# Routing a mixture-of-experts FFN: tokens scattered to expert-sorted slots instead of every expert for every token

**Profiler page.** One profiled execution on the slowest core, in us unless ns is written; L12 is line 12 of the kernel. 1 busy time (PEld: TensorE's weight loads), 2 busy tenths in 40 slices (PEclk: granted clock), 3 DMA queues, 4 the chain that ended last, 5 costly groups with the idle time before them and its releaser, 6 DMA issues.

```text
span 2227.3 us, 35203 instructions
## 1 busy us (share of the span) xinstructions
PE 1897.9 (85%) x12508; PEld 1268.5 (57%) x12508; DVE 1538.0 (69%) x3622; ACT 909.8 (41%) x2081; POOL 559.7 (25%) x681
## 2 busy tenths in 40 slices
PE   6888889999998587888878777777899999987897
PEld 2444435565555466776757555454677677665444
DVE  8888854454434899999984688874556666665557
ACT  2666651111111266566654455423344344433331
POOL 3222200000000233333323545211123233323330
PEclk8999999999999699899998899979999999999879
DMA  4543212000000433333302353207200000000966
GB/s 100 143 121 63 61 26 81 1 0 1 0 1 3 93 76 77 71 77 72 77 28 66 92 159 103 66 1 233 81 16 32 22 14 3 1 1 3 296 201 276
DMA packets 159965, 157.91 MB, mean 71 GB/s; under 512 B 84120, under 2 KB 138656, under 8 KB 155856
## 3 DMA queue, kind: packets, MB, share of 16 engines
q1 hardware_dynamic: 150480, 146.18, 24.0%
q0 software_dynamic: 6144, 8.82, 1.2%
q10 hardware_dynamic: 3168, 0.66, 0.1%
HBM read 103.14 MB, written 60.82 MB: 74 GB/s over the span
## 4 chain that ended last, share of the span: by engine, by line
PE 55%; DVE 31%; issue 7%; ACT 5%; DMA 1%; POOL 1%; ACTq 0%; DVEq 0%; POOLq 0%; SPq 0%
PE psum L984 11%; PE psum L1004 5%; PE psum L3076 5%; PE psum L3002 3%; PE psum L382 3%; DVE sbuf L535 3%; DVE sbuf L1540 3%; PE psum L3069 2%; DVE sbuf L1547 2%; PE psum L3051 2%; PE psum L345 2%; PE psum L3038 1%; PE psum L1903 1%; PE psum L367 1%; DVE sbuf L1569 1%
## 5 line engine op out<-in xcount | busy, mean ns | idle before, releaser
L984 PE MATMUL psum<-sbuf 128*128 128x512 f32 (+1 forms) x544 | 245.7, 594 | 0.0
L182 POOL TENSOR_TENSOR sbuf<-sbuf 128x1 f32<-128x1 f32 x128 | 72.7, 570 | 651.3 <-DVE sbuf L174 651.0
L3381 ACT ACTIVATE sbuf<-psum,sbuf 128x128 f32<-128x128 f32 x256 | 113.8, 454 | 188.3 <-DVE sbuf L3221 188.3
L535 DVE TENSOR_REDUCE sbuf<-psum 128x2 f32<-128x512 f32 x256 | 164.8, 685 | 31.6 <-PE psum L345 30.5
L1678 ACT ACTIVATE sbuf<-psum 128x512 f32<-128x512 f32 x256 | 139.8, 597 | 105.8 <-PE psum L1404 92.3
L1110 DVE SCALAR_TENSOR_TENSOR sbuf<-sbuf,psum 128x512 f32<-128x512 f32 (+1 forms) x68 | 46.8, 688 | 196.9 <-ACT sbuf L1173 196.9
L1173 ACT ACTIVATE sbuf<-psum 128x512 f32<-128x512 f32 (+1 forms) x68 | 40.7, 598 | 309.0 <-PE psum L984 309.0
L984 PEld LDWEIGHTS psum<-sbuf 128*128 128x128 f32 (+1 forms) x544 | 100.0, 187 | 105.6 <-issue 103.1
L682 ACT ACTIVATE sbuf<-psum 128x1024 f32<-128x1024 f32 x128 | 130.7, 1023 | 42.6 <-PE psum L367 35.8
L1004 PE MATMUL psum<-sbuf 128*128 128x256 f32 (+1 forms) x544 | 129.2, 380 | 0.7 <-DVE sbuf L1115 0.7
L345 PE MATMUL psum<-sbuf 112*128 112x256 bf16 x512 | 105.1, 290 | 22.6 <-DVE sbuf L535 17.1
(11 more groups left out here) (396 smaller groups left out, 4425.4 us busy)
## 6 DMA issues: line engine op xcount, KB each, us to landing
l_pair_outputs<-sbuf SPq DMA_DIRECT2D x24, 512.0 KB, 7.3
sbuf<-in_l_gu_pairs SPq DMA_DIRECT2D x32, 384.0 KB, 12.4
sbuf<-l_pair_outputs SPq DMA_DIRECT2D x16, 768.0 KB, 14.7
sbuf<-l_q_parts SPq DMA_DIRECT2D x16, 384.0 KB
l_q_parts<-sbuf SPq DMA_DIRECT2D x64, 96.0 KB, 2.1
sbuf<-l_q_parts SPq DMA_DIRECT2D x32, 192.0 KB
l_k_parts<-sbuf SPq DMA_DIRECT2D x64, 96.0 KB, 2.0
sbuf<-l_k_parts SPq DMA_DIRECT2D x32, 192.0 KB
```

The lines of the kernel that those rows point to most:

```text
L535: dve.tensor_reduce(top3[:, 2 * hp:2 * hp + 2, c], score_bank[v % 2].rearrange("p (j t) -> p j t", j=2), AXX, ALU.max, negate=True).then_i ...
L984: last = pe.matmul(up_bank[v % 2][0:M, n * BANK:(n + 1) * BANK], wn[:, k, fs], xt_t[blk % 2][:, k, :], start=(k == 0), stop=(k == KD - 1))
L3381: last = act.activation(e_t[u % 3][:, j * P:(j + 1) * P], score_bank[:, j * P:(j + 1) * P], ACT.Exp, bias=mt[:, j:j + 1], scale=rq[:, lo + ...
```

**Starting point.**

- median of 3 runs: 2223.92 us (2222.67 to 2229.87)
- profiled execution: 2228.67 us, its span 2227.3 us
- PE, DVE, ACT, POOL busy: 85%, 69%, 41%, 25%
- matmuls of the layer 0 FFN, L984 and L1004: 245.7 us and 129.2 us
- DMA over the span: 157.91 MB, 71 GB/s

**Reference program.**

```python
p = softmax(h @ gate_w.T)                    # 8 experts, the top 2 are taken, weights p
routed = sum over the 2 experts e:  p[e] * (silu(h @ fc1[e].T) * (h @ fc2[e].T)) @ proj[e].T      # 176 hidden
shared = sigmoid(h @ shared_gate_w.T) * (silu(h @ sfc1.T) * (h @ sfc2.T)) @ sproj.T               # 704 hidden
x = x + tanh(g_ffn[0]) * (routed + shared)         # added to all 2048 tokens
```

**Patch.** The experts leave the hidden axis; the shared expert alone stays in it (704 columns, 6 slices, 24 steps), and its gate is applied when it is added to x. Each token's row is written twice, with its weight and its pair number, to slots in DRAM that are sorted by expert and padded to tiles of 128: 39 tiles, enough for any routing. Ranks within an expert come from a triangular matmul. Then, for each tile, the weights of its expert are gathered (128 rows of 4864 bytes), the rows are loaded, both projections are computed with tokens on the output partitions, and the results are stored at their pair numbers; padded rows are dropped by the bounds check. At the end each block loads its pairs and adds them. The slot array is cleared during the attention stage by ten DMAs. The core of the diff:

```diff
-HID0 = E0 * F0 + FS0
-NF0 = -(-HID0 // P)
+NTOP0 = NB * P * 2
+NT0 = NTOP0 // P + E0 - 1
+NROW0 = NT0 + 1
+N_CLEAR0 = 10
+DX0 = D + 2
+EW0 = KD * 2 * F0 + 2 * D
+NW0 = 6
...
@@ def l0_ffn
+    late, later = Arena(m.sbuf, WORK_AT, L0_WIDE_AT), Arena(m.sbuf, m.l1_weights.rest.at, WORK_AT)
+    weights_t = [late.f32(EW0) for _ in range(NW0)]
+    xe_two = [late.f32(2 * DX0) for _ in range(3)]
+    ye_t = [later.f32(D) for _ in range(6)]
+    g_t = [rows_all[:, blk * 2 * BLK * D:(blk + 1) * 2 * BLK * D].rearrange("p (b k d) -> p b k d", b=BLK, k=2) for blk in range(NBLK)]
+    x_slots = m.dram("l0_slot_inputs", [NROW0 * P, DX0], F32)
+    pairs = m.dram("l0_pair_outputs", [NTOP0, D], F32)
...
+    def pe_rank():
+        n = NB * E0
+        pe.wait_ge(*picked.at(NBLK))
+        pe.wait_ge(*set_ready.at(4))
+        pe.matmul(rank_bank[:, 0:n], before, pick_t, start=True, stop=False, skip_group_check=True)
+        for b in range(NB - 1):
+            pe.matmul(rank_bank[:, (b + 1) * E0:n].rearrange("p (b e) -> p b e", e=E0), ones, pick[:, b:b + 1, :].broadcast_to([P, NB - 1 - b, E0]),
+                      start=False, stop=False, skip_group_check=True)
+        pe.matmul(rank_bank[:, n:2 * n], ones, pick_t, start=False, stop=True, skip_group_check=True).then_inc(*ranked.up())
...
+    def dve_add_shared(blk):
+        share = cuts(blk)["share"]
         dve.wait_ge(*projected.at(NF0 * (blk + 1)))
-        dve.scalar_tensor_tensor(xs, acc, m.gates[:, 4:5], xs, ALU.mult, ALU.add).then_inc(*x_done.up())
...
+        for i in range(BLK):
+            b = BLK * blk + i
+            dve.scalar_tensor_tensor(m.X[b], acc[:, i * D:(i + 1) * D], share[:, i], m.X[b], ALU.mult, ALU.add).then_inc(*x_shared.up())
...
+    def pool_scatter(b, k):
+        pool.indirect_dma_start(out=x_slots[:, :], out_offset=bass.IndirectOffsetOnAxis(ap=slot_t[k][:, b:b + 1], axis=0),
+                                in_=rows_t[:, b, k], in_offset=None, bounds_check=NROW0 * P - 1, oob_is_err=False).then_inc(*scattered[k].up(16))
...
+    def sp_clear(i):
+        n = NROW0 // N_CLEAR0
+        if i == 0:
+            sp.wait_ge(*cleared.at(1))
+        dst = x_slots[i * n * P:(i + 1) * n * P].rearrange("(p r) n -> p r n", p=P)
+        sp.dma_start(dst, zeros.unsqueeze(1).broadcast_to([P, n, DX0])).then_inc(*cleared.up(16))
...
+    def experts():
...
+        def weights_of(n):
+            return w_in[n % NW0 // 2].at(32 * (n // NW0) + 16 * min(2, NT0 - n // 2 * 2))
...
+        def pe_turn(n):
+            pe.wait_ge(*in_of(n))
+            if n >= 2:
+                pe.wait_ge(*x_kept.at(n - 1))
+            for k in range(KD):
+                last = pe.transpose(x_bank[n % 2][:, k * P:(k + 1) * P], xe_t[n % 6][:, k * P:(k + 1) * P], m.ident)
+            last.then_inc(*turned.up())
...
+        def pe_up(n):
+            xT, wn = split_cols(xeT_t[n % 2], KD), split_cols(weights_t[n % NW0][:, 0:KD * 2 * F0], KD)
+            pe.wait_ge(*x_kept.at(n + 1))
+            pe.wait_ge(*weights_of(n))
+            if n >= 2:
+                pe.wait_ge(*gates.at(n - 1))
+            else:
+                pe.wait_ge(*gated.at(NV))
+            for k in range(KD):
+                last = pe.matmul(ups_bank[n % 2][:, 0:2 * F0], xT[:, k], wn[:, k, :], start=(k == 0), stop=(k == KD - 1))
+            last.then_inc(*ups.up())
...
+        def pe_turn_hidden(n):
+            pe.wait_ge(*gates.at(n + 1))
+            if n >= 2:
+                pe.wait_ge(*h_kept.at(n - 1))
+            for j in range(2):
+                last = pe.transpose(h_bank[n % 2][0:FH0, j * P:(j + 1) * P], he_t[n % 2][:, F0 + j * FH0:F0 + (j + 1) * FH0], m.ident)
+            last.then_inc(*h_turned.up())
...
+        def pe_down(n):
+            wn = split_cols(weights_t[n % NW0][:, KD * 2 * F0:], 2)
+            pe.wait_ge(*h_kept.at(n + 1))
+            if n >= 2:
+                pe.wait_ge(*y_kept.at(n - 1))
+            else:
+                pe.wait_ge(*x_shared.at(NB))
+            for j in range(2):
+                last = pe.matmul(down_bank[n % 2][:, 0:D], heT_t[n % 2][:, j * P:(j + 1) * P], wn[0:FH0, j, :], start=(j == 0), stop=(j == 1))
+            last.then_inc(*downed.up())
...
+        def pe_experts():
+            for n in range(NT0 + 3):
+                if n < NT0:
+                    pe_turn(n)
+                if 1 <= n <= NT0:
+                    pe_up(n - 1)
+                if 2 <= n <= NT0 + 1:
+                    pe_turn_hidden(n - 2)
+                if n >= 3:
+                    pe_down(n - 3)
...
+        def dve_tile_gate(n):
+            th, h, up = he_t[n % 2][:, 0:F0], he_t[n % 2][:, F0:2 * F0], ups_bank[n % 2]
+            dve.wait_ge(*tanhs.at(n + 1))
+            dve.scalar_tensor_tensor(th, th, 1.0, up[:, 0:F0], ALU.add, ALU.mult).then_inc(*silus.up())
+            dve.wait_ge(*silus.at(n + 1))
+            if n >= 2:
+                dve.wait_ge(*h_turned.at(n - 1))
+            dve.tensor_tensor(h, th, up[:, F0:2 * F0], ALU.mult).then_inc(*gates.up())
...
+        def dve_keep_hidden(n):
+            dve.wait_ge(*h_turned.at(n + 1))
+            if n >= 2:
+                dve.wait_ge(*downed.at(n - 1))
+            dve.tensor_copy(heT_t[n % 2], h_bank[n % 2][0:FH0, 0:2 * P]).then_inc(*h_kept.up())
...
+        def dve_fold(blk):
+            g, xs = g_t[blk], m.x_all[:, blk * BLK * D:(blk + 1) * BLK * D].rearrange("p (b d) -> p b d", b=BLK)
+            dve.wait_ge(*g_in[blk].at(16))
+            dve.tensor_tensor(g[:, :, 0], g[:, :, 0], g[:, :, 1], ALU.add).then_inc(*m.chain.up())
+            dve.wait_ge(*m.chain.now())
+            dve.scalar_tensor_tensor(xs, g[:, :, 0], m.gates[:, 4:5], xs, ALU.mult, ALU.add).then_inc(*x_done.up())
...
+        def act_store(n):
+            act.wait_ge(*downed.at(n + 1))
+            if n >= 6:
+                act.wait_ge(*y_out[n % 6].at(16 * (n // 6)))
+            act.activation(ye_t[n % 6], down_bank[n % 2][:, 0:D], ACT.Copy, scale=xe_t[n % 6][:, D:D + 1]).then_inc(*y_kept.up())
...
+        def pool_gather(n):
+            if n >= NW0:
+                pool.wait_ge(*downed.at(n - NW0 + 1))
+            pool.indirect_dma_start(out=weights_t[n % NW0], out_offset=None, in_=A["l0_expert_rows"][:, :],
+                                    in_offset=bass.IndirectOffsetOnAxis(ap=row_t[:, n:n + 1], axis=0)).then_inc(*w_in[n % NW0 // 2].up(16))
...
+        def pool_store(n):
+            pool.wait_ge(*y_kept.at(n + 1))
+            pool.wait_ge(*own_ready.at(n + 1))
+            pool.indirect_dma_start(out=pairs[:, :], out_offset=bass.IndirectOffsetOnAxis(ap=pair_t[n], axis=0),
+                                    in_=ye_t[n % 6], in_offset=None, bounds_check=NTOP0 - 1, oob_is_err=False).then_inc(*y_out[n % 6].up(16))
...
+        def pool_experts():
+            pool.wait_ge(*slots_ready.at(3))
+            for n in range(NW0):
+                pool_gather(n)
+            for n in range(NT0):
+                if n + NW0 < NT0:
+                    pool_gather(n + NW0)
+                pool_store(n)
...
+        def sp_load_rows(g):
+            if g >= 3:
+                sp.wait_ge(*y_kept.at(2 * (g - 3) + 2))
+                sp.wait_ge(*own_ready.at(2 * (g - 3) + 2))
+            src = x_slots[2 * g * P:2 * (g + 1) * P].rearrange("(t p) n -> p t n", t=2)
+            sp.dma_start(split_cols(xe_two[g % 3], 2), src).then_inc(*x_in[g % 3].up(16))
...
+        def sp_experts():
+            for k in range(2):
+                sp.wait_ge(*scattered[k].at(16 * NB))
+            for g in range(NROW0 // 2):
+                sp_load_rows(g)
+            for i in range(6):
+                sp.wait_ge(*y_out[i].at(16 * len(range(i, NT0, 6))))
+            for blk in range(NBLK):
+                sp.dma_start(g_t[blk], pairs[blk * 2 * BLK * P:(blk + 1) * 2 * BLK * P].rearrange("(b p k) d -> p b k d", b=BLK, k=2)).then_inc(*g_in[blk].up(16))
```

More of the change, by code:

```diff
@@ L36 @@
 E0, F0, FS0 = 8, 176, 704
-HID0 = E0 * F0 + FS0
-NF0 = -(-HID0 // P)
+NF0 = -(-FS0 // P)
+FH0 = F0 // 2
+NTOP0 = NB * P * 2
[5 more added lines that the diff above has]
+NW0 = 6
+L0_WIDE_AT = 43246
 H1, HD1 = 32, 8
@@ L907, in l0_ffn @@
     w = m.l0f_weights
[L908 to L914, removed]
+    low = w.rest
+    rows_all = low.f32(NB * 2 * DX0)
+    rows_t = rows_all.rearrange("p (b k n) -> p b k n", b=NB, k=2)
+    zeros = low.f32(DX0)
+    he_t = [low.f32(2 * F0) for _ in range(2)]
@@ new lines, in l0_ffn @@
+    eq_all = low.f32(2 * NB * E0).rearrange("p (k b e) -> p k b e", k=2, b=NB)
+    pick_t = low.bf16(NB * E0)
+    pick = pick_t.rearrange("p (b e) -> p b e", b=NB)
+    table = ahead.f32(2 * NB + NT0 + 16 + E0 * E0 + 1)
+    xt_t = [split_cols(ahead.f32(KD * BANK), KD) for _ in range(NBLK)]
+    small = [ahead.f32(140) for _ in range(NBLK)]
+    pair_of, tiles_of = split_cols(table[:, 0:2 * NB], NB), table[:, 2 * NB:2 * NB + NT0]
+    iota8 = tiles_of[:, 0:E0]
+    at = 2 * NB + NT0
```

(201 more changed lines are left out.)

175 lines of the change are left out of this document (67 added, 108 removed).

**Outcome.** Run time went down by 3.0%.

The kernel takes 2159.98 us (median of four runs, three of them between 2154.79 and 2160.91 us; the fourth, 2463.8 us at a clock of 0.687 over its whole length, is left out of the ratio). The ratio to the kernel before is 0.9698, 95% interval 0.9671 to 0.9725. The profiled execution took 2159.05 us, its span 2157.2 us, where the span before was 2227.3 us. The change makes the kernel faster by 3%.

A forecast was written before the change was run, and what follows sets the result against it. TensorE was taken to bound the old FFN, row buffers the new tiles. Shared part to 466 us, tiles 180 plus 8 to 657, tail 22 to 679 instead of 714: about 35 us saved, 2187 us, between 2147 and 2228.

The forecast's parts named there:

- the shared part and the hidden routing: Layer 0 FFN: 22 shared-expert steps, 115 us plus a few for the router, ending near 466 us; 40 us of scatters mostly hidden.
- what paces the tiles: Routed tile loop: only three double row buffers, each load waiting for a store one iteration before its rows are needed.
- The rival: Tile loop, six-buffer run: DMA can't exceed 240 GB/s, so the kernel stays within 5 us of 2160; no chance given.
- the forecast 3.0 us a tile: Tile loop: TensorE needs 2.5 us of matrix passes a tile, 3.0 us with gaps; DMA 2.8, Pool 2.5.
- 4.6 us a tile: Tile loop: mixture of 8.1 us a pair at full clock and 5.3 us a tile at half clock; 180 us for 39.
- the tail: After the tiles: last store, 4 MB of pairs loaded back and the folds, 22 us; layer 1 starts near 679 us.
- The stated way to a slower kernel: Tile loop: half clock and rows landing in 7 us give 6.4 us a tile, kernel about 2260 us; slower 0.13.

**Why the prediction was right, and where its sizes were off.**

The prediction said 2187 us, with a range of 2147 to 2228, and the kernel took 2160 us where it had taken 2224: the right way and within the range, but 64 us gained where 37 were forecast.

**The main cause.** The kernel is faster because TensorE, which was busy for 366.9 of the 368.9 us of this FFN, has far less to do in it. 66 steps in 368.9 us became 22 steps in 128.0 us, 240.9 us less; the routed part costs 154.6 us for the tiles and 18.4 us until layer 1 starts, 173.0 us together. The difference, 67.9 us, is the gain (the whole span fell by 70.1). Running 60 tiles instead of 39 brought the kernel to 2232.59 us, where the kernel before, timed beside it, took 2223.89 us: the gain is the matmul work saved minus a price per tile. What a dense slice costs stands in the kernel before (start, us; L984 the up projections, L993 the selection matmul, L1004 the down projection):

```profile
454.91 3.60 PE L984 MATMUL psum<-sbuf 128*128 128x512 f32 x8
458.34 0.38 PE L993 MATMUL psum<-sbuf 96*128 96x512 bf16 x1
458.56 1.89 PE L1004 MATMUL psum<-sbuf 128*128 128x256 f32 x8
```

Eight float32 instructions of 512 columns, that is four matmuls, take 3.43 us from start to start, 0.86 us a matmul, where the bf16 matmul of 512 columns takes 0.22 us. By the Trainium skill, FP8 and Floating Point Precision, TensorE Precision Notes, true float32 makes four passes through the array; the trace agrees.

**Held: the shared part and the hidden routing.** Predicted to end near 466 us with the 32 scatters ending at the same time; the last shared down projection starts at 469.6 us, and the scatters ran from 429.2 to 470 us, 1.27 us apart, under the shared expert's matmuls. The stretch took 128.0 us, 13 us more than the 115 us of 22 steps: the router, the transposes and the down projections of the two early steps cost more than "a few us".

**Held: what paces the tiles.** The prediction said that TensorE, DMA and Pool all fit in 3 us a tile and that the three row buffers would not, since a load may start only one tile before its rows are needed. So it was: TensorE waited for rows 35.2 us at 18 of 20 loads. With six buffers this fell to 5.7 us and the loop from 148.5 to 120.0 us; the kernel took 2117.51 us. The rival, that DMA could bring no more, falls: DMA went from 221 to 273 GB/s over the loop, and to 303 to 312 in its middle. But part of the lateness came from gathers in flight at the same time. Without the gathers after the sixth, but with three buffers, TensorE waited at the same 18 places for 21.1 us, the loop took 121.6 us and the kernel 2126.9 us; with six buffers and without those gathers no wait was left after the start, the loop took 102.7 us and the kernel 2103.26 us. So 148.5 - 102.7 = 45.8 us of the loop went into DMA that came late. 29.4 us of it are the waits for rows after the first, and about 12 us are six tiles that followed the longest waits and took 4.2 to 5.0 us instead of 2.49. More row buffers alone win back 28.5 us. The remaining 17.3 us are what the gathers still cost; whether by too few weight buffers, by the rate of DMA or by Pool's issues was not tested.

That none of the three is a limit is true of the forecast 3.0 us a tile. It is not of the 2.49 us that TensorE needs: some 0.89 MB a tile at 312 GB/s is 2.8 us, and two indirect issues of 1.27 us on Pool are 2.5 us.

**Missed in size: 4.6 us a tile.** The loop took 148.5 / 39 = 3.8 us. The forecast added up 3.0 us for TensorE, 0.6 for the store and 4.5 for the load, 8.1 us for a pair of tiles at full clock, and took the mean towards half clock, 9.2. A pair with a short landing took 2.75 + 0.50 + 2.75 = 6.0 us, the mean pair 7.6. Three terms were too dear, the load above all:
- The tile on TensorE was put at 3.0 us with gaps. At full clock it is 2.49 us, back to back. Why there are no gaps was not tested.
- The row load was put at 4.5 us, down from layer 3's 4.9 to 7.0 us for twice the bytes. It landed in 2.6 us at best and 3.2 us in the median; four loads after the start took 5.3 to 6.4 us. Without the gathers after the sixth the median was 2.7 us and no load after the start took over 3.7, so the long landings come with the gathers. DMA moved 219 GB/s in this stage and 321 in layer 3; how much of the difference is this and how much the bytes was not separated. By the Trainium skill, DMA: Bandwidth & Descriptors, Anatomy of one DMA, a transfer costs about 2.0 us and its bytes at 436 GB/s; for the 264 KB of a pair of tiles an estimate by that is 2.6 us. Its fit is for the GpSimd path, and these loads go out on SyncE, but the shortest landing agrees, 2.6 us.
- The clock was taken as half low. It was 0.87 over the loop: after the usual wait of 0.5 to 1.5 us the next tile took 2.5 us, as at full speed; after the two waits of 1.9 us it took 4.2 us, and after the four of 3.4 to 4.5 us 4.2 to 5.0 us. In the slowest two of these the granted clock was 0.50 throughout, the lower of its two levels.

By the Trainium skill, TensorE: Matmul & The Clock Gate, HAM oscillation, a matmul loop whose piece of compute is shorter than the DMA wait behind it starts every piece at the low clock. This loop is not of that shape, as the two tiles between waits took 5 us and more and no wait after the start over 4.5 us; yet it lost the clock after six of its waits, and kept it after the others.

**Held: the tail.** Put at 22 us from the last tile to layer 1; from the last down projection's end at 624.7 us to the first instruction of layer 1 at 644.65 us it is 20.0 us. TensorE does nothing in it.

The stated way to a slower kernel (half clock throughout and rows landing in 7 us) needed both at once; single loads and single tiles were like that, the loop as a whole was not.

In the profile layer 1 starts 34 us earlier than forecast, at 644.6 instead of 679 us: the shared part ended 6 us later (471.6 for 466), the tiles took 36 us less (154.6 for 191) and the tail 4 us less (18.4 for 22). The error in the kernel's time is smaller, 27 us, as the profiled run of the kernel before lay 5 us above its median and the forecast itself was rounded down: 466 + 180 + 8 is 654 us and not 657, and 35 us off 2224 is 2189 and not 2187.

**What to carry to other kernels.**

Count how early a buffer comes free against how long its load takes from issue to landing: three buffers of two tiles left 1.9 us of other work (a tile of 2.5 us less the time until the freeing store) for a load of 2.6 to 6.4 us, and six made the tile loop 28.5 us shorter and the kernel, by the medians, 42 us faster, with no other change. Routing to sorted slots pays by the matmul steps it removes and costs a price per tile and a tail that no engine's busy time shows; compute both, and look for the number of tiles that uses up the saving (an estimate from the gain of 64 us and 3.5 to 4.2 us for each further tile: 15 to 18 tiles more than the 39, and 60 were already slower). And when a row's latency is taken from another stage, take it with that stage's DMA load. Price each engine again at the pace of the fastest one: what fits in 3.0 us a tile need not fit in 2.5.

**What was not expected of the hardware.**

Indirect DMAs of 128 rows, one after another, cost Pool about 0.97 us and 0.30 us of issue for short rows and long ones: 1032 bytes in the scatters (972 ns), 4864 bytes in the gathers (957 ns). A gather of 0.62 MB landed in 4.4 to 9.5 us while its Pool instruction was over after one, so the longer rows cost DMA time and latency, and no more of Pool's.

The stages from layer 1 on, with the same TensorE instructions in every kernel here, took 1512.6 us in the profile of the change, 1510.0 with six buffers, 1500.3 with 60 tiles and 1497.7 with six buffers and without the later gathers. Differences of the whole kernel under 15 us say little of a stage; the windows of the stage do.
